# VectorE computes t1 and the last pair's final adds, t3's bank copies move, and the five shared pairs stand at units 20, 22, 24, 26 and 28

**Trace summary.** How to read it: one execution, slowest core, us unless ns; L and a number is a source line. 1 busy time by engine, 2 the same in 40 slices (tenths; PEclk the granted TensorE clock), 3 DMA queues, 4 the chain that set the end, 5 groups by cost and what they waited for, 6 DMA issues and landing times.

```text
span 378.1 us, 4676 instructions; the slowest of 8 cores (370.8 to 378.1 us)
## 1 busy us (share of the span) xinstructions
PE 358.3 (95%) x1572; PEld 294.3 (78%) x1572; DVE 311.1 (82%) x539; ACT 236.5 (63%) x376; POOL 123.1 (33%) x109
## 2 busy tenths in 40 slices
PE   8999999999999999999999999999999979899960
PEld 6877888888888888888888888788888857788850
DVE  1799899999999999996689889997987989985320
ACT  2579866864867445554253669888777497895320
POOL 0040733000029920057852144123421535222220
PEclk9999999999999999999999999999999999999995
DMA  7999996305003313313300033366668477666785
GB/s 172 343 335 295 321 322 188 131 11 200 25 0 111 102 58 120 124 46 111 113 0 0 2 111 111 113 85 86 82 84 166 57 95 117 94 78 75 181 167 86
DMA packets 24936, 46.45 MB, mean 123 GB/s; under 512 B 2256, under 2 KB 2512, under 8 KB 24912
## 3 DMA queue, kind: packets, MB, share of 16 engines
q1 hardware_dynamic: 19152, 35.66, 30.0%
q0 software_dynamic: 5760, 10.49, 20.8%
HBM read 18.88 MB, written 27.26 MB: 122 GB/s over the span
## 4 chain that ended last, share of the span: by engine, by line
PE 74%; DVE 10%; issue 4%; SPq 4%; DMA 3%; ACT 2%; POOL 1%; DVEq 0%; ACTq 0%
PE acc L606 25%; PE acc L608 25%; PE acc L607 25%; SPq L449 4%; DMA ring<-x 3%; DVE x_parts L966 1%; DVE ring L1034 1%; DVE t L1004 1%; DVE input_stats L888 1%; POOL out L570 1%; ACT ring L723 1%; ACT x_parts L674 1%; DVE x_parts L964 1%; DVE held L1015 1%; DVE third_sum L1015 1%
## 5 line engine op out<-in xcount | busy, mean ns | idle before, releaser
L606 PE MATMUL acc<-x_parts,w_lo 128*128 128x512 f32 x388 | 151.2, 390 | 0.9 <-DVE w_lo L956 0.7
L608 PE MATMUL acc<-x_parts,w_hi 128*128 128x512 f32 x388 | 151.0, 389 | 0.0
L607 PE MATMUL acc<-x_parts,w_hi 128*128 128x512 f32 x388 | 151.0, 389 | 0.0
L606 PEld LDWEIGHTS acc<-x_parts,w_lo 128*128 128x128 f32 x388 | 72.8, 188 | 17.1 <-DVE x_parts L1027 1.5
L660 ACT ACTIVATE x_parts<-ring,moments 128x512 fp32r<-128x512 f32 x79 | 54.1, 717 | 49.8 <-PE acc L608 32.6
L1027 DVE SCALAR_TENSOR_TENSOR x_parts<-ring,moments,x_parts 128x512 fp32r<-128x512 f32 x88 | 78.1, 916 | 8.4 <-ACT x_parts L660 6.5
L607 PEld LDWEIGHTS acc<-x_parts,w_hi 128*128 128x128 f32 x388 | 72.8, 188 | 15.1
L608 PEld LDWEIGHTS acc<-x_parts,w_hi 128*128 128x128 f32 x388 | 72.8, 188 | 15.1
L570 POOL DMA_DIRECT2D out<-ring x40 | 36.3, 1126 | 97.7 <-issue 52.2
L896 DVE BATCH_NORM_STATS2 sum_stats<-ring 128x6 f32<-128x512 f32 x64 | 40.5, 675 | 4.0 <-POOL ring L499 4.0
L1034 DVE TENSOR_TENSOR ring<-ring,acc 128x512 f32<-128x512 f32 x47 | 30.1, 678 | 12.4 <-ACT acc L723 12.4
(11 more groups left out here) (93 smaller groups left out, 430.1 us busy)
## 6 DMA issues: line engine op xcount, KB each, us to landing
ring<-x SPq DMA_DIRECT2D x64, 256.0 KB, 11.4
out<-ring SPq DMA_DIRECT2D x15, 1024.0 KB, 5.1
out<-ring POOLq DMA_DIRECT2D x40, 256.0 KB, 5.3
w_raw<-w SPq DMA_DIRECT2D x8, 256.0 KB, 11.2
out<-ring SPq DMA_DIRECT2D x3, 256.0 KB, 3.3
out<-ring SPq DMA_DIRECT2D x2, 128.0 KB, 5.5
bias<-b SPq DMA_DIRECT2D x1, 4.0 KB, 11.3
```

The lines of the kernel that those rows point to most:

```text
L606: pe.matmul(bank, w_of(u, k, o, 1), x_hi(s), start=opens(u, k), stop=False, skip_group_check=resumes(u, k))
L607: pe.matmul(bank, w_of(u, k, o, 0), x_lo(s), start=False, stop=False, skip_group_check=resumes(u, k))
L608: pe.matmul(bank, w_of(u, k, o, 0), x_hi(s), start=False, stop=closes(u, k), skip_group_check=resumes(u, k)).then_inc(steps_done, 1)
```

**Timings so far.**

| | before |
|---|---|
| time, median of 3 runs | 382.35 us (381.08 to 397.83) |
| the profiled execution's own time | 379.87 us |
| span of its slowest core, core 3 | 378.1 us |
| spans of cores 0 to 7 | 372.4, 376.7, 372.8, 378.1, 371.2, 373.2, 370.8, 374.2 us |
| TensorE matmuls busy | 358.3 us, 95% of the span |
| VectorE busy | 311.1 us, 82% |
| ScalarE busy | 236.5 us, 63% |
| GpSimd busy | 123.1 us, 33% |
| one add of VectorE into `ring` (L1034) | 0.68 us |
| t1 by GpSimd (L561) | 10 instructions, 17.3 us |
| adds onto `out` by DMA (L570) | 40 issues of 256 KB, 5.3 us to landing |
| last add of VectorE ends, core 3 | 366.05 us |
| last add of VectorE ends, core 6 | 366.64 us |

**Task.**

```python
x: (8, 64, 128, 512) float32; W: (512, 512); b: (512,)

def _conv(X, W, b):
    return jnp.tanh(jnp.einsum('btsd,do->btso', X, W) + b)

x = x + _conv(_gn(x), L0_conv_W, L0_conv_b)
x = x + _conv(_gn(x), L1_conv_W, L1_conv_b)
```

**Change tried.** t1 is computed by VectorE, after the low parts of t4, instead of by GpSimd. The copy of t3's first bank comes between two high parts on ScalarE. The pairs stand at 20, 22, 24, 26 and 28 instead of 19, 21, 24, 26 and 28, so plain units are 16 to 19, 30 and 31 instead of 16 to 18, 23, 30 and 31. The last pair (28, 29) leaves `BY_DMA`: VectorE adds its 8 outputs, and SyncE stores the two chunks whole (32 adds by DMA are left, and 8 early stores).

```diff
--- before.py
+++ after.py
@@ -66,7 +66,7 @@
 COUNTED_UP_TO = [sum(map(len, COUNTED[:k])) for k in range(KT + 1)]
 
 
-SHARED = (19, 21, 24, 26, 28)
+SHARED = (20, 22, 24, 26, 28)
 
 
 PRODUCTS = (("x11", None, 0), ("t1", 0, 1), ("t2", 1, 0), ("x21", None, 2), ("t3", 2, 0), ("t4", 4, 0), ("x22", 3, 1))
@@ -78,7 +78,7 @@
 COLS = CHANNELS // 2
 
 
-BY_DMA = tuple(v for u in SHARED for v in (u, u + 1))
+BY_DMA = tuple(v for u in SHARED[:-1] for v in (u, u + 1))
 
 
 KEPT = ("x11", "t2", "t3")
@@ -551,21 +551,8 @@
                 add(second, o)
             invert(1, KT - 1)
 
-            def make_t1(u):
-
-                if pair(u):
-                    pool.wait_ge(lo_ready, item_count[SHARED[pair(u) - 1], ("t1", 1)])
-                else:
-                    pool.wait_ge(shared_lo_ready, W_SPLITS_OF_T1)
-                for j in range(2):
-                    pool.tensor_tensor(t1[:, j], ring[:, j, chunk_of(u + 1)], ring[:, j, chunk_of(u)], ALU.subtract)\
-                        .then_inc(t1_ready, 1)
-
-            make_t1(SHARED[0])
             pool.wait_ge(first_stored, 16 * len(BY_DMA))
             for u, o in dma_outputs:
-                if u in SHARED[:-1] and o == 0:
-                    make_t1(SHARED[pair(u) + 1])
                 pool.wait_ge(tanh_done, output_count[u, o])
                 pool.dma_start(out[chunk_of(u), o], ring[:, o, chunk_of(u)], accum_op=ALU.add).then_inc(dma_added, 16)
             pool.wait_ge(dma_added, 16 * len(dma_outputs))
@@ -856,8 +843,9 @@
                 highs_at(n + 12, n + 14)
                 keep_product(u, "t2", 1)
                 squash(u, 0)
-                highs_at(n + 14, n + 16)
+                high_at(n + 14)
                 keep_product(u, "t3", 0)
+                high_at(n + 15)
                 squash(u, 1)
                 keep_product(u, "t3", 1)
                 highs_at(n + 16, n + 18)
@@ -1006,6 +994,16 @@
                     else:
                         dve.wait_ge(lo_ready, item_count[u, ("t2", j)])
                         dve.tensor_tensor(t2[:, j], t2[:, j], ring[:, 2 + j, chunk_of(u)], ALU.subtract).then_inc(t_ready, 1)
+
+            def make_t1(u):
+
+                if pair(u):
+                    dve.wait_ge(lo_ready, item_count[SHARED[pair(u) - 1], ("t1", 1)])
+                else:
+                    dve.wait_ge(shared_lo_ready, W_SPLITS_OF_T1)
+                for j in range(2):
+                    dve.tensor_tensor(t1[:, j], ring[:, j, chunk_of(u + 1)], ring[:, j, chunk_of(u)], ALU.subtract)\
+                        .then_inc(t1_ready, 1)
 
             def combine(u, name, o):
 
@@ -1216,6 +1214,8 @@
                 if u - 2 in SHARED:
                     combine(u - 2, "c12", 0)
                     combine(u - 2, "c12", 1)
+                    if u - 2 == SHARED[-1]:
+                        add_each((u - 2, 0), (u - 2, 1), (u - 2, 2))
                 else:
                     add_each((u - 1, 0), (u - 1, 1))
                 low_at(n + 7)
@@ -1227,10 +1227,14 @@
                 if not prepared:
                     make_t(u + 1, "t2")
                 if u + 2 == SHARED[0]:
-                    low_shared_w(0, W_SPLITS_OF_SUMS)
+                    low_shared_w(0, W_SPLITS_OF_T1)
+                    make_t1(u + 2)
+                    low_shared_w(W_SPLITS_OF_T1, W_SPLITS_OF_SUMS)
                 if u + 1 == SHARED[0]:
                     low_shared_w(W_SPLITS_OF_SUMS, len(W_SPLITS))
                 lows_at(n + 8, n + 11)
+                if u - 2 == SHARED[-1]:
+                    add_each((u - 1, 2), (u - 2, 3), (u - 1, 3), (u - 1, 0), (u - 1, 1))
 
             def during_pair(u, n):
 
@@ -1245,6 +1249,8 @@
                     add_each((u - 1, 2), (u - 1, 3))
                 make_t(u, "t4")
                 lows_at(n + 8, n + 12)
+                if u in SHARED[:-1]:
+                    make_t1(SHARED[pair(u) + 1])
                 combine(u, "c11", 0)
                 lows_at(n + 12, n + 14)
                 combine(u, "c11", 1)
```

**Effect.** The kernel now needs 4.3% less time.

| | before | after |
|---|---|---|
| time, median | 382.5 us (4 runs) | 365.86 us (4 runs) |
| ratio | | 0.957 (0.953 to 0.961) |
| the profiled execution's own time | 379.87 us | 365.77 us |
| span of the slowest core | 378.1 us (core 3) | 364.0 us (core 6) |
| spans of the eight cores | 370.8 to 378.1 us | 361.6 to 364.0 us |

The last line is worked out from the starts of the matmuls in the trace: wherever two starts after 205 us stand more than 0.3 us apart, what exceeds the usual 0.227 us is summed, for each core. The kernel is 4.3% faster; its profiled slowest core ends 14.1 us earlier. One of the four runs of each kernel was slow (397.83 us before; 386.43 us after, with two cores at a mean granted clock of 0.922), and the ratio leaves these two out.

What follows compares the result with a forecast made beforehand. TensorE was taken to set layer 1's time, with GpSimd's late adding DMAs delaying the end. Last add 366.6, minus 2.5 for breaks, plus 4.2 for the store gave 368.3 us of span, so 371 us timed, range 366 to 377.

Steps and rivals of the forecast that it cites:

- VectorE is no longer held up by GpSimd's t1: Layer 1: two low parts on VectorE took 4.67 us beside GpSimd's t1, usually 1.41; moving t1 to VectorE ends that contention.
- has room for t1's two instructions: Layer 1, pair to pair: VectorE needs 18.1 us with t1 (about 1.3 us a pair), against TensorE's 19.0.
- The strongest case against the change: Layer 1's five pairs: VectorE falls behind through waits on ScalarE, 2 to 3 us a pair; kernel ends at about 384 us.
- 2.5 us of 3.8 us of breaks would be won: Layer 1, 300 to 340 us: TensorE idles 3.8 us; 2.5 counted as won because VectorE's fit is tight.
- The mechanism of the breaks: Layer 1: VectorE crawls while GpSimd computes t1, 3.3 us more for two low parts; TensorE then waits 1.70 us.
- the queue would be through ahead of TensorE's end: Kernel's end: without the last pair, remaining adding DMAs belong to sums made before about 330 us and finish before TensorE.
- the end would come 4.2 us behind the last add: Kernel's end: last add plus a plain store, about 4.2 us as on core 6 (366.64 to 370.8).
- VectorE's 8 adds fall in its idle time: Last pair's outputs: VectorE's 8 adds (5.4 us) fall where it had nothing to do during units 30 and 31.
- The sum: Slowest core's span: 366.6 - 2.5 + 4.2 = 368.3 us against 378.1; timed runs lie 2 to 4 us above, so 371.

**Why the prediction was right in its direction and too careful in its size.**

**The main cause.** Two things held the end of the kernel, and the change took both away. t1, a difference of inputs for each pair of units, was computed on GpSimd, and TensorE lost 4.4 to 6.9 us a core in layer 1, where it loses nothing with t1 on VectorE. And the last 8 of the 40 adds onto `out` by DMA kept the kernel running: on six of eight cores the last adding DMA landed after every plain store, and the kernel ended up to 12.1 us behind VectorE's last add. The whole change took 365.86 us, 0.957 of the time before. With t1 alone given back to GpSimd the kernel took 377.15 us, 0.995 of before; with the last pair's adds alone given back to DMA 381.06 us, 1.007 of before. With only these two parts made, and the places of the pairs and t3's copy as they were, it took 365.76 us, 0.959 of before, and TensorE lost 0.3 us a core: beside these two parts the rest of the change is worth no more than that. The two gains can't be added up from single undoings, because the end is the later of two ends: TensorE's path, and the queue of adds by DMA. A faster TensorE with the old queue gains nothing (ratio 1.007). And with t1 alone given back TensorE lost 7.6 to 13.1 us, more than in the kernel before; why is not shown. Of the loss before, 1.3 to 1.4 us a core (two breaks near 236 and 245 us) is not t1's alone: it went with t1 on GpSimd but the pairs and t3's copy as in the change, and it shrank to 0.3 us with only t1 and the adds changed.

**That VectorE is no longer held up by GpSimd's t1, and has room for t1's two instructions (18.1 of 19.0 us a pair).** Right. Between 300 and 319 us, a pair's length, on core 3 VectorE is busy 17.9 of 19 us and TensorE all of it; the longest VectorE instruction in layer 1 takes 0.75 us, where it took 4.46. The strongest case against the change, VectorE falling behind through waits on ScalarE by 2 to 3 us a pair, did not occur at all.

**That 2.5 us of 3.8 us of breaks would be won.** This is the step that failed. The mechanism was right, the term too small: all the breaks went, and on core 6, with whose last add the sum began, that add moved from 366.64 to 360.13 us, by 6.5 us. Of these, 6.0 are what TensorE had lost in layer 1, and some 0.5 lie in layer 0, where the time lost runs from 2.7 to 4.9 us over the cores of both kernels. Three things were wrong in the term. The 3.8 us were read as TensorE's idle time between 300 and 340 us of core 3. By the starts of its matmuls that core lost 4.5 us in this stretch and 1.3 us more in two breaks near 236 and 245 us, outside it. On four other cores the granted clock stood at 1.2 GHz for 3.4 us after a break of about 2 us, another 1.4 to 1.6 us each; core 3, whose profile was read, had none of it. And a third was taken off for VectorE being nearly full, where nothing had to be taken off: TensorE lost 0.0 us on all eight cores.

**The mechanism of the breaks.** The prediction named one, GpSimd blocking VectorE, and in the kernel before it is enough by itself: on the four cores where ScalarE never waited over 0.61 us for t1 (after 240 us), TensorE lost 4.4 to 5.5 us after 290 us. On one of them two VectorE instructions beside t1 took 4.88 us, the sum behind them came late, ScalarE waited 2.88 us for it, and TensorE 2.05 us for ScalarE's copy. The experiments show a second. With t1 on GpSimd made so early that ScalarE hardly waited for it (after 240 us at most 0.93 us, and not at all on five cores), VectorE was still blocked and TensorE lost 3.2 to 6.7 us a core. With the same t1 cut into short pieces no VectorE instruction took over 1.22 us, but t1 came late, ScalarE waited up to 6.3 us for it after 240 us, and TensorE lost 7.4 to 10.9 us. In the kernel before such waits, of up to 4.5 us, stand on the other four cores; these lost no more than the first four, 3.0 to 5.3 us, and what the waits added there is open. The Trainium skill, "SBUF — State Buffer", section "SBUF: two separate sides", says of the port pair that VectorE and GpSimd share that it is an exclusive lock, held for the whole instruction, by a VectorE instruction with two SBUF inputs too when the GpSimd one reads SBUF. The trace agrees for the case of t1: in the kernel before, single VectorE instructions with two SBUF inputs took up to 4.46 us beside it, about 0.7 us otherwise.

**That the queue would be through ahead of TensorE's end, and that the end would come 4.2 us behind the last add.** Right for seven cores: TensorE's last matmul starts at 357.9 to 359.2 us, and their last adding DMA lands at 346.2 to 357.1. On the slowest, core 6, it lands at 359.14, 0.2 us after that core's last matmul starts. The end comes 2.1 to 3.9 us behind the last add. The 4.2 us were read from a core of before on which an adding DMA was still under way beside the last store (they land at 370.04 and 370.34), so they were not the plain store's alone. The room is small: with 3.6 to 5.1 us of other work for GpSimd per pair the last issue slid from 340 to 348 us to 353 to 359, and the end to 5.7 to 7.7 us behind the last add.

**That VectorE's 8 adds fall in its idle time.** Right: on the slowest core they run between 340.1 and 345.7 us, TensorE runs on, and the next chunk's adds start at 346.9, after 1.2 us of idle time.

**The sum.** 368.3 us of span were forecast, 364.0 measured: 4.0 us are the way to the last add (6.5 us of gain between 366.6 and 360.1, not 2.5), 0.3 the end. On top, 2.7 us were added from span to time, where the profiled execution shows 1.8. The forecast of 371 us was 5 us too high, and its lower bound of 366 just above the 365.86 measured.

**What to carry to other kernels.**

When two things end a kernel, here a saturated engine and a queue of DMAs, look for what each does alone before adding gains up: here a gain of 4.3% fell to 0.5% with the one undone and to nothing with the other. Work given to an engine whose queue is in order inherits the waits of everything ahead of it; t1 was 3.5 us of work a pair on an engine that was busy for a third of the span, and with the pairs at their new places its consumer waited up to 10 us for it. Count what the busiest engine loses from the starts of its instructions, over its whole stage and on every core: idle time in one stretch of one core showed 3.8 us, where the eight cores lost 4.4 to 6.9. And when a DMA is to be out of the way, look at when it lands, not only when it is issued.

**What the runs showed of the hardware.**

- In the kernel before, after 240 us, beside GpSimd's two back-to-back subtractions (2.9 to 3.6 us together) one VectorE instruction took up to 4.46 us, where about 0.7 us is usual: it did not get done between the two. With eight pieces, each waiting for the piece before, the longest VectorE instruction was 1.22 us, but the t1 took 5.3 to 7.3 us.
- Adds by DMA of 256 KB onto `out` went through at about 3.4 us each at the end of the queue (8 more of them moved the last issue by 27 us). The Trainium skill, "DMA: Bandwidth & Descriptors", section "SWDGE vs HWDGE vs iDMA", ties accumulation during a DMA to GpSimd's queue; no run here tried another.
- A break of 2.2 to 2.4 us was followed, on four of eight cores of the kernel before, by 3.4 us at 1.2 GHz; on the other four, with breaks of 1.8 to 2.5 us, the clock did not fall. With no breaks the clock stayed at 2.4 GHz up to the last matmuls on every core.
